# Max rows inside the score products, joined exponentials, and out rows scaled by ScalarE and GpSimd in a ViT tower

## The chip, the cores and the metric

The kernel runs on one core of one Trainium2 chip. The metric is the device time of one execution in microseconds (us). TensorE is called PE, VectorE DVE, ScalarE ACT, GpSimd POOL, SyncE SP.

## The reference, cut to what matters

Eight images of 3x256x256 become 8x256x256. Each passes a gray sum and two 3x3 edge filters, then attention and a feed-forward layer with residuals. The attention, 16 heads of 16 over 256 tokens, is what the change touches:

```python
q = (x @ Wq + bq).reshape(Bb, Nn, H, D)
k = (x @ Wk + bk).reshape(Bb, Nn, H, D)
v = (x @ Wv + bv).reshape(Bb, Nn, H, D)
q = jnp.einsum('bnhe,ei->bnhi', q, Wp)
k = jnp.einsum('bnhe,ei->bnhi', k, Wp)
scores = jnp.einsum('bnhi,bmhi->bnhm', q, k) / math.sqrt(D)
attn = jax.nn.softmax(scores, axis=-1)
out = jnp.einsum('bnhm,bmhe->bnhe', attn, v).reshape(Bb, Nn, E)
```

## The kernel before, in words

All products are made of high and low parts of the operands, so that a float32 product becomes three products. First comes the filter and q, k, v stage (turns `tok`, `xt`, `qkv` over four pairs of images, `PAIRS`). The parts of q and k go to DRAM (`store_qk`, L423) and come back stacked, three rows for each of the 16 of a head, 48 rows (`SPLIT`) for each of two heads, at partitions 0 and 64 (`load_qk`, L429, twelve loads for each half of a pair).

Then comes the attention loop over 64 slots (`SLOTS`); a slot is a unit of two heads of one image, eight slots make an image (batch). Its order is written out by hand on each engine:

- PE (L1475 to L1496): `scores_by_query` (Q, L1298) for the slot `AHEAD` = 10 later, into the ring; `scores_by_key` (K, L1312) for this slot; in odd slots also `attend` (A, L1339) for the four heads two and three slots back, 16 products into one bank. Even slots issue Q before K, odd ones K before Q. Behind A stand the transposes `neg` (L1360) and `out_rows` (L1368), in the slots that `neg_after` (L310) and `out_after` (L318) give.
- DVE: `largest` (L918) reduces the two banks that Q wrote to the negated maximum of each query; `scale_out` (L928) takes the reciprocal of the sums and scales the attention of an out entry.
- POOL (L763 to L784): `split_max` (L642) splits the maxima into a high and a low part; `add_attention` (L656) adds the scaled attention to the hidden rows; and, in the slots of the list `spare`, one step of the preparation of the feed-forward weights (`w1_step`, `w2_step`) or of the second normalisation (`normalise`).
- ACT: `exp_head` (L1130) twice a slot, `copy_av` (L1146) in odd slots, `neg_rows` (L1139) copies the transposed maxima to `negrow`.

The ring is three PSUM banks. Its `entries` are, in PE's order, the two heads of each Q, the neg entries and the out entries; entry n uses bank n mod 3 and must wait until entry n - 3 has been drained (`wait_room`, L376). Q waits for both its banks before its first product.

K first writes the negated maximum to a bank by a product of `negrow` with a 0/1 matrix `pick` (L1330, one of 512 columns for each head) and adds the scores of keys on top (L1335, four of 256 columns). ACT's exponential of that bank, 128x512 for one head, goes to `probs`. Before the loop the first ten Qs are issued among the qkv turns (`HEAD_AT`, L306).

```python
if n >= 4:
    eng.wait_ge(s_exp, n - 2)
for v in range(2):
    rows = slice(HALF * v, HALF * v + SPLIT)
    eng.matmul(p2[(n + v) % 4]..., pick[rows, ...]..., negrow[rows, u // 4]..., start=True, stop=False)
```

After the loop the feed-forward stage runs (`fc1`, `fc2`, `silu`, `y_low`).

Of the kernel before, what the change touches and what calls it, by code (L numbers as in the profile page):

```python
# [5 lines left out]
def vit_tower_kernel(nc, x, scharr, Wq, bq, Wk, bk, Wv, bv, Wp, ln_gamma, ln_beta,  # L6
# [9 lines left out]
    ALU = mybir.AluOpType  # L16
# [27 lines left out]
    AHEAD = 10  # L44
    GROUPS = B * 4
    XBUF = 4
    PBUF = 11
    OBUF = 6
# [32 lines left out]
    pick = at("pick", 18.5, [P, 4], fp32r)  # L81
    picked = at("picked", 18.5625, [P, 4], fp32)
# [37 lines left out]
    masks = at("masks", 141.25, [P, 3, HALF], fp32)  # L120

# [22 lines left out]
    otr_b = at("otr_b", 65, [P, 2, N], fp32)  # L144
# [14 lines left out]
    yf = at("yf", 57, [P, 2, COLS], fp32)  # L159
    osb = at("osb", 61, [P, 2, COLS], fp32)  # L160
# [3 lines left out]
    qk_dram = nc.dram_tensor("qk_parts", [PAIRS, 2, 2, E, COLS], fp32).ap()  # L164
# [9 lines left out]
    with ctx:  # L174
# [3 lines left out]
        bank = [ctx.enter_context(nc.psum_tensor(f"bank{r}", [P, COLS], fp32)) for r in range(8)]  # L178
        p2 = bank[3:7]
        av = bank[7]  # L180
# [17 lines left out]
        s_pick = sem("pick_ready")  # L198
# [101 lines left out]
        def freed(key):  # L300
# [6 lines left out]
                   ("qkv", 3, 0): 6, ("qkv", 3, 1): 7, ("qkv", 3, 3): 8, ("qkv", 3, 4): 9}  # L307
        NEG_AT = {("qkv", 2, 5): 0}

        def neg_after(s):  # L310

            b, i = s // UNITS, s % UNITS
            if s == 1:
                return (0, 1)
            if i in (3, 7) and b + 1 < B:
                return (b + 1, i // 4)

        def out_after(s):  # L318

            b, i = s // UNITS - 1, s % UNITS  # L320
            if b >= 0 and i in ((3, 5) if b < B - 1 else (3, 4)):
                return (b, i // 4 if b == B - 1 else (i - 3) // 2)
# [29 lines left out]
        drained = {key: n for n, key in enumerate(key for key in entries if key[0] != "neg")}  # L352
# [17 lines left out]
        def wait_drained(eng, key):  # L370
            if key[0] == "neg":
                eng.wait_ge(s_neg, 2 * key[1] + key[2] + 1)
            else:
                eng.wait_ge(s_done, drained[key] + 1)

        def wait_room(eng, *keys):  # L376

            used = sorted((before[key] for key in keys if before[key]), key=lambda key: entry[key])
            for kind in (True, False):
                last = [key for key in used if (key[0] == "neg") == kind][-1:]  # L380
                if last:
                    wait_drained(eng, last[0])
# [30 lines left out]
        def _(eng):  # L413
# [9 lines left out]
            def store_qk(p, i):  # L423
                op, m = QKV[i]
                wait_read(eng, ("qkv", p, i))
                for part, src in enumerate((qk_h, qk_l)):
                    eng.dma_start(qk_dram[p, op, part, m * P:(m + 1) * P, :], src[:, i, :].bitcast(fp32)).then_inc(s_store[i], 16)

            def load_qk(p, m, k):  # L429

                r = p % 2
                op, slot, v = k // 6, k // 2 % 3, k % 2
                part = ((0, 1, 0), (0, 0, 1))[op][slot]
                dst = (qs, ks)[op]
                first = HALF * v + slot
                src = qk_dram[p, op, part, m * P:(m + 1) * P, :].rearrange("(u v d) t -> v d u t", v=2, d=D)[v]
                eng.dma_start(dst[first:first + SPLIT - 2:3, r, m * 4:(m + 1) * 4, :].bitcast(fp32), src).then_inc(s_load[r][m], 16)
# [48 lines left out]
            for m in range(KE):  # L486
                stored(0, m)
                for k in range(12):
                    load_qk(0, m, k)
            for i in range(4):  # L490
                store_qk(1, i)
# [4 lines left out]
            eng.wait_ge(s_wvready, 1)  # L496
            stored(1, 0)
            for k in range(12):
# [4 lines left out]
            for k in range(12):  # L503
                load_qk(1, 1, k)
            for i in range(4):
                store_qk(3, i)

# [3 lines left out]
            for part in range(4):  # L511
                load_ffn(0, part)

            for s in range(SLOTS):
                for p in (2, 3):
                    first = UNITS * (2 * p - 3) + 4
                    for m in range(KE):
                        k = s - first - 4 * m
                        if 0 <= k < 4:
# [3 lines left out]
                            for i in range(3 * k, 3 * k + 3):  # L523
# [17 lines left out]
        def _(eng):  # L541
# [65 lines left out]
            link(eng.memset(negsplit[:], 0.0))  # L607

# [184 lines left out]
        def _(eng):  # L793
# [134 lines left out]
            def scale_out(b, t):  # L928
# [4 lines left out]
                link(eng.reciprocal(recip[:, t], v[:, :, D]))  # L933
                if u >= 2:
                    eng.wait_ge(s_h2, u - 1)
                eng.tensor_tensor(att[:, u % 2, :].rearrange("p (h d) -> p h d", d=D), v[:, :, 0:D],  # L936
# [87 lines left out]
            eng.wait_ge(s_ident, 1)  # L1024
            link(eng.tensor_reduce(picked[:], ident[:].rearrange("p (v c r u) -> p u v c r", v=2, c=8, r=2)[:, :, :, 0], AX.XY, ALU.add))
            eng.tensor_copy(pick[:], picked[:]).then_inc(s_pick, 1)  # L1026

            for s in range(END):  # L1030
# [4 lines left out]
                if out_after(s):  # L1035
                    if out_after(s)[0] == B - 1:
                        y_low(out_after(s)[1])
# [22 lines left out]
        def _(eng):  # L1060
# [69 lines left out]
            def exp_head(n):  # L1130
                eng.wait_ge(s_p2, n // 2 + 1)
                if n == 0:

                    eng.wait_ge(s_gray, B)
                if n >= PBUF:
                    eng.wait_ge(s_av, (n - PBUF) // 4 + 1)
                eng.activation(probs[:, n % PBUF], p2[n % 4][:, :], ACT.Exp).then_inc(s_exp, 1)  # L1137

            def neg_rows(b, half):  # L1139
                key = ("neg", b, half)  # L1140
                wait_entry(eng, key)
                if b >= 1:
                    eng.wait_ge(s_p2, UNITS * (b - 1) + 4 * (half + 1))
                eng.activation(negrow[:, half], entry_bank(key)[0:NCOL, 0:N], ACT.Copy).then_inc(s_neg, 1)

# [388 lines left out]
```

## Time and profile before

| | |
|---|---|
| median of two runs | 295.14 us (295.04 to 295.24) |
| the profiled execution | 295.12 us |
| its span, first to last instruction | 293.4 us |
| attention loop, first K to first fc2 | 91.14 to 201.25 us |
| granted PE clock | 1.00 |

The span is what the trace covers; some 1.7 us lie outside it. A row of a timeline gives the start from the span's beginning, the duration, engine, line, instruction, tiles and, in brackets, how long the engine had been idle and what released it. Durations of instructions that are pipelined overlap, so what one more of them costs is read from start to start.

### The profile page before, as it was taken

The numbers are of one execution on the slowest core, as the hardware profiler recorded it, in microseconds if no ns is written. First come the engines' busy times: TensorE is split into PE (matmuls) and PEld (weight loads), VectorE is DVE, ScalarE is ACT, GpSimd is POOL, SyncE is SP. The second block draws the span as 40 slices with busy tenths as digits, with TensorE's granted clock in tenths as the row PEclk, the third lists the DMA queues.
The fourth block names the chain that finished last, engine by engine and source line by source line (L and its number), as shares of the span: only waits on it lengthen the run. The fifth ranks groups of instructions, "written<-read, shape, count | busy, mean of one in ns | idle before, by whom it ended". The sixth has DMA issues, their size and how long they took to land.

```text
span 293.4 us, 6337 instructions
## 1 busy us (share of the span) xinstructions
PE 278.5 (95%) x2336; PEld 216.5 (74%) x2336; DVE 205.5 (70%) x394; ACT 173.1 (59%) x330; POOL 145.3 (50%) x286
## 2 busy tenths in 40 slices
PE   5999787999998999999999999999999999999996
PEld 5876657786876666666666665668998899989985
DVE  7659899469988888888898886717926724632323
ACT  2457987855323886777777786786343354434450
POOL 7894488111100028592768655086589399400000
PEclk9999999999999999999999999999999999999999
DMA  6968658998989706776680000000001000200202
GB/s 203 310 196 244 164 181 263 188 273 256 320 229 351 249 31 165 187 206 213 176 180 5 0 2 1 2 3 0 2 0 59 16 0 11 64 0 0 74 0 72
DMA packets 27310, 35.90 MB, mean 122 GB/s; under 512 B 5184, under 2 KB 16272, under 8 KB 27280
## 3 DMA queue, kind: packets, MB, share of 16 engines
q1 hardware_dynamic: 27184, 35.43, 42.0%
q8 instruction: 18, 0.29, 0.4%
q10 hardware_dynamic: 96, 0.07, 0.1%
q14 instruction: 12, 0.10, 0.1%
HBM read 24.42 MB, written 10.49 MB: 119 GB/s over the span
## 4 chain that ended last, share of the span: by engine, by line
PE 70%; DVE 10%; ACT 6%; issue 5%; POOL 4%; DMA 3%; ACTq 1%; SPq 1%; DVEq 0%; POOLq 0%
PE bank L1227 35%; PE bank L1355 9%; PE bank L1307 9%; PE bank L1330 5%; PE bank L1335 4%; DVE negmax L925 4%; PE bank L1373 3%; DMA halo_x<-in_x 2%; PE bank L1365 2%; PE bank L1244 2%; PE bank L1381 1%; ACTq L401 1%; ACT absd L1104 1%; ACT hid L1101 1%; POOL rstd L639 1%
## 5 line engine op out<-in xcount | busy, mean ns | idle before, releaser
L925 DVE TENSOR_REDUCE negmax<-bank 128x2 f32<-128x512 f32 x128 | 82.0, 683 | 6.9 <-PE bank L1307 6.5
L1137 ACT ACTIVATE probs<-bank 128x512 f32<-128x512 f32 x128 | 66.3, 602 | 30.6 <-PE bank L1335 30.6
L979 DVE TENSOR_TENSOR y_l<-yf,y_h 128x512 fp32r<-128x512 f32 x32 | 24.1, 754 | 38.6 <-ACT yf L1163 38.5
L1160 ACT ACTIVATE y_h<-bank,b1col 128x512 fp32r<-128x512 f32 x32 | 22.0, 689 | 47.7 <-PE bank L1227 47.6
L1227 PE MATMUL bank<-w_h,y_h 128*128 128x256 f32 x128 | 36.8, 288 | 0.4 <-DVE osb L987 0.4
L1227 PE MATMUL bank<-w_l,y_h 128*128 128x256 f32 x128 | 36.2, 282 | 0.0
L1227 PE MATMUL bank<-w_h,y_l 128*128 128x256 f32 x128 | 36.1, 282 | 0.0
L1355 PE MATMUL bank<-probs,vals 128*32 128x256 f32 x512 | 34.3, 385 | 0.0
L1307 PE MATMUL bank<-ks,qs 48*128 48x256 f32 x256 | 32.1, 328 | 1.8 <-DVE negmax L925 0.9
L1307 PEld LDWEIGHTS bank<-ks,qs 48*128 48x128 f32 x256 | 19.3, 184 | 15.9 <-DVE negmax L925 7.6
L1330 PE MATMUL bank<-negrow,pick 48*128 48x512 f32 x128 | 26.1, 404 | 0.6 <-DVE pick L1026 0.6
L650 POOL TENSOR_SCALAR negsplit<-negmax 128x8 fp32r<-128x8 f32 x32 | 5.9, 204 | 41.3 <-DVE negmax L925 37.3
L1335 PEld LDWEIGHTS bank<-qs,ks 48*128 48x128 f32 x256 | 24.2, 184 | 2.7
L1227 PEld LDWEIGHTS bank<-w_h,y_h 128*128 128x128 f32 x128 | 24.4, 190 | 1.9 <-DVE y_l L979 0.8
L1227 PE MATMUL bank<-nt_h,w_h 128*128 128x512 f32 x64 | 25.8, 402 | 0.0
L1335 PE MATMUL bank<-qs,ks 48*128 48x256 f32 x256 | 25.5, 276 | 0.0
L1227 PE MATMUL bank<-nt_h,w_l 128*128 128x512 f32 x64 | 25.3, 395 | 0.0
L1227 PE MATMUL bank<-nt_l,w_h 128*128 128x512 f32 x64 | 25.0, 390 | 0.0
L1227 PEld LDWEIGHTS bank<-w_h,y_l 128*128 128x128 f32 x128 | 24.4, 191 | 0.7
L660 POOL TENSOR_TENSOR hid<-hid,att 128x256 f32<-128x256 f32 x16 | 12.1, 755 | 25.5 <-DVE att L936 25.4
L1227 PEld LDWEIGHTS bank<-w_l,y_h 128*128 128x128 f32 x128 | 24.4, 190 | 0.0
L1163 ACT ACTIVATE yf<-bank,b1col 128x512 f32<-128x512 f32 x32 | 21.8, 682 | 0.0
(164 smaller groups left out, 598.3 us busy)
## 6 DMA issues: line engine op xcount, KB each, us to landing
xr<-in_x SPq DMA_DIRECT2D x8, 768.0 KB, 7.3
qs<-qk_parts SPq DMA_DIRECT2D x48, 128.0 KB, 3.4
ks<-qk_parts SPq DMA_DIRECT2D x48, 128.0 KB, 3.5
qk_parts<-qk_h SPq DMA_DIRECT2D x16, 256.0 KB, 3.4
qk_parts<-qk_l SPq DMA_DIRECT2D x16, 256.0 KB, 3.8
wraw<-in_L_ffn_fc_q SPq DMA_DIRECT2D x4, 512.0 KB, 4.1
wscale<-in_L_ffn_fc_scales SPq DMA_DIRECT2D x4, 512.0 KB, 7.5
out<-osb SPq DMA_DIRECT2D x16, 128.0 KB, 1.8
```

Of the source, the lines that this page charges most:

```text
L660: eng.tensor_tensor(h, h, att[:, u % 2, :], ALU.add).then_inc(s_h2, 1)
L925: eng.tensor_reduce(negmax[:, b % 2, u, v], entry_bank(key)[:, :].rearrange("p (t k) -> p t k", t=NT), AX.X, ALU.max, negate=True).then_in ...
L979: eng.tensor_tensor(y_l[:, p % 2, f], yf[:, n % 2], y_h[:, p % 2, f].bitcast(fp32), ALU.subtract).then_inc(s_y, 1)
L1137: eng.activation(probs[:, n % PBUF], p2[n % 4][:, :], ACT.Exp).then_inc(s_exp, 1)
L1160: eng.activation(y_h[:, p % 2, f], src, ACT.Silu, bias=b1col[:, f:f + 1])
L1163: eng.activation(yf[:, n % 2], src, ACT.Silu, bias=b1col[:, f:f + 1]).then_inc(s_silu, 1)
L1227: ins = eng.matmul(dst, l, r, start=first and i == 0, stop=i == len(steps) - 1 and not more_after)
L1307: ins = eng.matmul(entry_bank(("head", k, v))[:, t * N:(t + 1) * N], qs[rows, r, u, c + t * P:c + (t + 1) * P], ks[rows, r, u, c:c + N], s ...
L1330: eng.matmul(p2[(n + v) % 4][:, :].rearrange("p (t n) -> p t n", t=NT), pick[rows, u % 4:u % 4 + 1].broadcast_to([SPLIT, P]), negrow[rows, ...
L1335: ins = eng.matmul(p2[(n + v) % 4][:, t * N:(t + 1) * N], ks[rows, r, u, c + t * P:c + (t + 1) * P], qs[rows, r, u, c:c + N], start=False, ...
L1355: ins = eng.matmul(av[OROWS * j:OROWS * (j + 1), 0:N], vals[:, b, t, h * VW:h * VW + OROWS], probs[:, (4 * G + j) % PBUF, t * N:(t + 1) * ...
L1373: ins = eng.transpose(entry_bank(key)[:, g * P:(g + 1) * P], otr_of(4 * b + g)[:, t * P:(t + 1) * P], ident[:])
```

## The change

Five things are done together.

1. The split maxima become two more rows of the stacks (`PARTS` = 2, 50 rows a head): `negrow` is stored to DRAM (`store_max`) and loaded into rows 48 and 49 of `qs` (`load_max`); the same rows of `ks` are filled with ones (`stack_ones`). The pick products are gone, and K is four products of 256 columns.
2. `exp_slot` makes the exponentials of both heads of a slot in one instruction of 128x1024, from two adjoining banks.
3. For all images but the last, an out entry is copied by ACT (`copy_out`, 128x512) and POOL's `add_attention` raises the sums to the power -1 (128x16), scales (128x256) and adds. DVE's `scale_out` remains for the last image.
4. `AHEAD` is 12; two more Qs go among the qkv turns. neg moves from slots 3 and 7 to 1 and 5 of each eight, the split from 1 and 5 to 0 and 4, out from 3 and 5 to 3 and 7.
5. The loads of a half of a pair are eight instead of twelve, with the same bytes.

```diff
-    AHEAD = 10
+    AHEAD = 12
...
         def neg_after(s):
             b, i = s // UNITS, s % UNITS
-            if s == 1:
-                return (0, 1)
-            if i in (3, 7) and b + 1 < B:
+            if s >= 0 and i in (1, 5) and b + 1 < B:
                 return (b + 1, i // 4)
         def out_after(s):
             b, i = s // UNITS - 1, s % UNITS
-            if b >= 0 and i in ((3, 5) if b < B - 1 else (3, 4)):
-                return (b, i // 4 if b == B - 1 else (i - 3) // 2)
+            if b >= 0 and i in ((3, 7) if b < B - 1 else (3, 4)):
+                return (b, i // 4)
...
+            def store_max(b, half):
+                eng.wait_ge(s_neg, 2 * b + half + 1)
+                eng.dma_start(neg_dram[b, half], negrow[0:MROWS, half].bitcast(fp32)).then_inc(s_negst[half], 16)
+            def load_max(b, half):
+                r, c = (b // 2) % 2, (b % 2) * N
+                eng.wait_ge(s_negst[half], 16 * (b + 1))
+                for v in range(2):
+                    first = HALF * v + SPLIT
+                    src = neg_dram[b, half, HALF * v:HALF * v + 4 * PARTS].rearrange("(a u) n -> a u n", a=PARTS)
+                    eng.dma_start(qs[first:first + PARTS, r, 4 * half:4 * half + 4, c:c + N].bitcast(fp32), src).then_inc(s_maxrow[half], 16)
...
             for s in range(SLOTS):
+                if neg_after(s - 1):
+                    store_max(*neg_after(s - 1))
+                if neg_after(s - 3):
+                    load_max(*neg_after(s - 3))
...
             def add_attention(b, t):
                 u = NT * b + t
                 wait_drained(eng, ("out", b, t))
+                if b < B - 1:
+                    v = out_s[:, u % 2].rearrange("p (h r) -> p h r", r=OROWS)
+                    link(eng.tensor_tensor(recip[:, t], v[:, :, D], mone[:], ALU.pow))
+                    link(eng.tensor_tensor(att[:, u % 2, :].rearrange("p (h d) -> p h d", d=D), v[:, :, 0:D],
+                                           recip[:, t].unsqueeze(2).broadcast_to([P, HEADS, D]), ALU.mult))
...
             for s in range(END):
                 b = s // UNITS
-                if s % UNITS == 1 and b + 1 < B:
-                    split_max(b + 1, 0)
-                if s % UNITS == 5 and b + 1 < B:
-                    split_max(b + 1, 1)
+                if s % UNITS in (0, 4) and b + 1 < B:
+                    split_max(b + 1, s % UNITS // 4)
                 if out_after(s):
                     add_attention(*out_after(s))
...
+            def copy_out(b, t):
+                u = NT * b + t
+                wait_entry(eng, ("out", b, t))
+                if u >= 2:
+                    eng.wait_ge(s_h2, u - 1)
+                eng.activation(out_s[:, u % 2], entry_bank(("out", b, t))[:, :], ACT.Copy).then_inc(s_oc, 1)
...
             for s in range(SLOTS):
-                exp_head(2 * s)
-                exp_head(2 * s + 1)
+                exp_slot(s)
                 if s % 2 == 1 and 3 <= s < SLOTS - 1:
                     copy_av((s - 3) // 2)
                 if neg_after(s):
                     neg_rows(*neg_after(s))
+                if out_after(s):
+                    copy_out(*out_after(s))
...
                 if u % 4 == 0:
-                    wait_drained(eng, ("neg", b, u // 4))
+                    eng.wait_ge(s_maxrow[u // 4], 32 * (b + 1))
...
-                if n >= 4:
-                    eng.wait_ge(s_exp, n - 2)
-                for v in range(2):
-                    rows = slice(HALF * v, HALF * v + SPLIT)
-                    eng.matmul(p2[(n + v) % 4][:, :].rearrange("p (t n) -> p t n", t=NT), pick[rows, u % 4:u % 4 + 1].broadcast_to([SPLIT, P]),
-                               negrow[rows, u // 4].unsqueeze(1).broadcast_to([SPLIT, NT, N]), start=True, stop=False)
+                if s >= 2:
+                    eng.wait_ge(s_exp, s - 1)
                 for t in range(NT):
                     for v in range(2):
-                        rows = slice(HALF * v, HALF * v + SPLIT)
-                        ins = eng.matmul(p2[(n + v) % 4][:, t * N:(t + 1) * N], ks[rows, r, u, c + t * P:c + (t + 1) * P],
-                                         qs[rows, r, u, c:c + N], start=False, stop=t == NT - 1)
+                        rows = slice(HALF * v, HALF * v + STACK)
+                        ins = eng.matmul(p2[s % 2][:, v, t * N:(t + 1) * N], ks[rows, r, u, c + t * P:c + (t + 1) * P],
+                                         qs[rows, r, u, c:c + N], start=True, stop=True)
```

## Rows read from the trace of the kernel before

**Rows 1.** The page's first part: busy us, share of the span, instructions of each engine.

```profile
PE 278.5 (95%) x2336; PEld 216.5 (74%) x2336; DVE 205.5 (70%) x394; ACT 173.1 (59%) x330; POOL 145.3 (50%) x286
```

**Rows 2.** The chain that ended last: start, us, what.

```profile
91.14 0.50 PE bank L1330 x2
...
93.95 0.50 PE bank L1307 x4
...
109.72 0.50 PE bank L1307 x4
...
122.96 0.50 PE bank L1307 x4
```

**Rows 3.** Window of eight slots: busy us of each engine, granted clock, DMA share, GB/s.

```profile
109.72:122.96 13.24, 13.15 (x157) 8.70 (x158) 11.46 (x21) 10.06 (x22) 9.96 (x16) 1.00 0.69 173
```

**Rows 4.** Timeline of PE, one pair of slots and the next one's second Q.

```profile
116.02 0.43 PE L1365 MATMUL bank<-ident,negsplit 128*112 128x128 f32 x2
116.46 0.50 PE L1307 MATMUL bank<-ks,qs 48*128 48x256 f32 x4
116.80 0.39 PE L1330 MATMUL bank<-negrow,pick 48*128 48x512 f32 x2
117.03 0.40 PE L1335 MATMUL bank<-qs,ks 48*128 48x256 f32 x4
...
117.84 0.50 PE L1307 MATMUL bank<-ks,qs 48*128 48x256 f32 x4
118.27 1.07 PE L1355 MATMUL bank<-probs,vals 128*32 128x256 f32 x16
119.27 0.50 PE L1307 MATMUL bank<-ks,qs 48*128 48x256 f32 x4
...
120.62 0.50 PE L1307 MATMUL bank<-ks,qs 48*128 48x256 f32 x4
```

**Rows 5.** Timeline of DVE, the same two pairs.

```profile
117.00 2.63 DVE L925 TENSOR_REDUCE negmax<-bank 128x2 f32<-128x512 f32 x4 [0.59 <-PE bank L1307]
119.87 2.57 DVE L925 TENSOR_REDUCE negmax<-bank 128x2 f32<-128x512 f32 x4 [0.24 <-PE bank L1307]
```

**Rows 6.** Groups and lines: busy, mean ns; or min/median/max ns.

```profile
L1120 ACT ACTIVATE xt_h<-bank 128x512 fp32r<-128x512 f32 x8 | 4.3, 595 | 1.2 <-PE bank L1272 1.1
...
L653 POOL TENSOR_TENSOR negsplit<-negmax,negsplit 128x8 f32<-128x8 f32 x32 | 5.8, 206 | 1.3
...
L639 POOL TENSOR_TENSOR rstd<-vareps,mhalf x8: 698/702/1137, 25.1 to 67.8; 128x2 f32<-128x2 f32 x8
...
L668 POOL TENSOR_TENSOR rstd<-vareps,mhalf x4: 1019/1019/1298, 169.1 to 231.8; 128x4 f32<-128x4 f32 x4
```

**Rows 7.** SP's timeline (issues), and DMA issues: KB each, median us to landing.

```profile
83.60 3.78 SPq L437 DMA_DIRECT2D ks<-qk_parts  x6
...
qk_parts<-qk_h SPq DMA_DIRECT2D x16, 256.0 KB, 3.4
...
out<-osb SPq DMA_DIRECT2D x16, 128.0 KB, 1.8
```

**Rows 8.** Timeline of all engines, from DVE's scaling of an out entry through POOL's split.

```profile
110.01 0.42 DVE L936 TENSOR_TENSOR att<-bank,recip 128x256 f32<-128x256 f32 x1
...
110.58 0.73 POOL L660 TENSOR_TENSOR hid<-hid,att 128x256 f32<-128x256 f32 x1 [1.79 <-DVE att L936]
...
111.28 2.63 POOL L710 TENSOR_TENSOR w1full<-w1full,wscale 128x512 f32<-128x512 f32 x2
...
113.99 0.37 POOL L650 TENSOR_SCALAR negsplit<-negmax 128x8 fp32r<-128x8 f32 x2
...
114.44 0.36 POOL L653 TENSOR_TENSOR negsplit<-negmax,negsplit 128x8 f32<-128x8 f32 x2
```

**Rows 9.** Timeline of POOL, two steps of the second normalisation.

```profile
170.18 0.20 POOL L670 TENSOR_TENSOR share<-rstd 128x4 f32<-128x4 f32 x1
170.46 0.20 POOL L671 TENSOR_TENSOR share<-share,mv 128x4 f32<-128x4 f32 x1
...
178.12 2.30 POOL L682 TENSOR_SCALAR n<-hid,nmean,rboth 128x256 f32<-128x256 f32 x4
```

More of the change, by code:

```diff
@@ L176, in sem @@
             return ctx.enter_context(nc.semaphore(name))
-        bank = [ctx.enter_context(nc.psum_tensor(f"bank{r}", [P, COLS], fp32)) for r in range(8)]
-        p2 = bank[3:7]
-        av = bank[7]
+        bank = [ctx.enter_context(nc.psum_tensor(f"bank{r}", [P, COLS], fp32)) for r in range(3)]
+        p2 = [ctx.enter_context(nc.psum_tensor(f"slot{r}", [P, 2, COLS], fp32)) for r in range(2)]
+        bank += [p2[r][:, v] for r in range(2) for v in range(2)]
+        av = ctx.enter_context(nc.psum_tensor("av", [P, COLS], fp32))
+        bank.append(av)
         s_scharr = sem("scharr_loaded")
@@ L350, in vit_tower_kernel, with taken_by_scalar @@
         assert len(entry) == len(entries)
-        drained = {key: n for n, key in enumerate(key for key in entries if key[0] != "neg")}
+        def taken_by_scalar(key):
+            return key[0] == "neg" or key[0] == "out" and key[1] < B - 1
+        drained = {key: n for n, key in enumerate(key for key in entries if not taken_by_scalar(key))}
         ebank, before, held = {}, {}, {}
@@ L378, in wait_room @@
             used = sorted((before[key] for key in keys if before[key]), key=lambda key: entry[key])
-            for kind in (True, False):
-                last = [key for key in used if (key[0] == "neg") == kind][-1:]
+            for kind in ("neg", "out", None):
+                last = [key for key in used if (key[0] if taken_by_scalar(key) else None) == kind][-1:]
                 if last:
@@ L434, in load_qk @@
                 dst = (qs, ks)[op]
-                first = HALF * v + slot
-                src = qk_dram[p, op, part, m * P:(m + 1) * P, :].rearrange("(u v d) t -> v d u t", v=2, d=D)[v]
-                eng.dma_start(dst[first:first + SPLIT - 2:3, r, m * 4:(m + 1) * 4, :].bitcast(fp32), src).then_inc(s_load[r][m], 16)
+                rows = qk_dram[p, op, m * P:(m + 1) * P]
+                if k // 2 % 2 == 0:
+                    first, last = HALF * v, HALF * v + 2 * D
+                    src = rows.rearrange("(u v d) a t -> v (d a) u t", v=2, d=D)[v]
+                else:
+                    first, last = HALF * v + 2 * D, HALF * v + 3 * D
+                    src = rows[:, 1 - op].rearrange("(u v d) t -> v d u t", v=2, d=D)[v]
@@ new lines, in load_qk, with stack_ones @@
+                eng.dma_start(dst[first:last, r, m * 4:(m + 1) * 4, :].bitcast(fp32), src).then_inc(s_load[r][m], 16)
+            def stack_ones(r):
+                eng.wait_ge(s_ones[0], 1)
+                for v in range(2):
+                    first = HALF * v + SPLIT
+                    eng.dma_start(ks[first:first + PARTS, r].rearrange("p u (b n) -> p (u b) n", n=N).bitcast(fp32),
+                                  ones[:].unsqueeze(1).broadcast_to([PARTS, 2 * UNITS, N])).then_inc(s_ones[1 + r], 16)
@@ L487, in _ @@
                 stored(0, m)
-                for k in range(12):
+                for k in range(LOADS):
                     load_qk(0, m, k)
+            stack_ones(0)
             for i in range(4):
@@ L496, in _ @@
             eng.wait_ge(s_wvready, 1)
+            stack_ones(1)
             stored(1, 0)
-            for k in range(12):
+            for k in range(LOADS):
                 load_qk(1, 0, k)
@@ L502, in _ @@
             stored(1, 1)
-            for k in range(12):
+            for k in range(LOADS):
                 load_qk(1, 1, k)
-            for i in range(4):
+            store_max(0, 0)
+            for i in range(2):
                 store_qk(3, i)
+            load_max(0, 0)
+            for i in range(2, 4):
+                store_qk(3, i)
+            store_max(0, 1)
             wait_filled(eng, ("qkv", PAIRS - 1, 0))
@@ L510, in _ @@
                 eng.wait_ge(s_store[i], 32 * PAIRS)
-            for part in range(4):
+            for part in range(2):
+                load_ffn(0, part)
+            load_max(0, 1)
+            for part in range(2, 4):
                 load_ffn(0, part)
             for s in range(SLOTS):
+                if neg_after(s - 1):
+                    store_max(*neg_after(s - 1))
+                if neg_after(s - 3):
+                    load_max(*neg_after(s - 3))
                 for p in (2, 3):
@@ L1392, in fc1 @@
                     elif n == 2:
[L1393 removed]
+                        eng.wait_ge(s_exp, SLOTS)
                     else:
```

80 lines of the change are left out of this document (46 added, 34 removed).

## The prediction

> **What bounds the kernel now.** The engine totals come first [rows 1]: PE is busy for 95% of the span and no other engine is near it. The change works almost wholly in the attention loop, so the windows and the chain of waits are read there next. Eight slots take 13.24 us (chain, 109.72 to 122.96) [rows 2]; in them PE is busy 13.15 us, DVE 11.46, ACT 10.06, POOL 9.96, at granted clock 1.00 [rows 3]. That looks like a kernel bound by PE, and a change that takes instructions from PE looks right. The timeline shows a second bound right below it. I call the stretch from one even slot's Q (query scores) to the next a pair: Q K K Q A, then the neg or out transposes. The pair at 116.46 lasts 2.81 us with PE never idle [rows 4]; its first Q yields to DVE 0.54 us later (reduction at 117.00), four reductions then take 2.57 to 2.63 us, 0.64 apiece [rows 5], and a Q that waits for a reduction starts 0.75 us after that reduction began (119.87 to 120.62) [rows 4, 5].
>
> **The change part by part.**
>
> *The two pick products go.* A pick product starts 0.23 us before the products behind it (116.80 to 117.03) [rows 4]. Two a pair make 0.47 us, 15 us over 64 slots if PE were the only bound. It isn't. The ring has three banks. In the new order every pair has exactly one neg or out entry, so five entries a pair: the second Q needs the first reduction of the first Q, and the next pair's first Q needs the last reduction of this one (its second bank is the one three entries back). From the first Q at 0: reduction at 0.54, second Q at 0.54 + 0.75 = 1.29, its first reduction at 1.83 (by its own 0.54, or behind the first two, 0.54 + 2 x 0.64 = 1.82), its second at 2.47, next pair's Q at 2.47 + 0.75 = 3.22. PE needs 1.29 + 0.43 (Q to A, 117.84 to 118.27) + 1.00 (A, 118.27 to 119.27) + 0.43 (transposes) = 3.15 [rows 4]. So a pair takes about 3.23 us with or without the pick products: PE merely idles where they were. Eight slots become 4 x 3.23 = 12.92, against 13.24: -0.32, and over the six rounds -1.9. The first ten slots (93.95 to 109.72, 15.77 us [rows 2]) become three pairs of 3.23 and two without an entry of 2 x 1.35 = 2.70: 15.1, so -0.6. The two added rows of the products lie in the idle 0.5 us.
>
> *The last ten-odd slots* have no Q any more. Twelve slots save 12 x 0.23 = 2.8 us of pick products and two Qs some 0.8; the late exponentials and the last additions can take all of it. I take -2.0, from -3.6 to 0.
>
> *Both exponentials at once, and the copy of the out rows, on ACT.* ACT is busy 10.06 us in eight slots [rows 3]. Two copies of 128x512 at 0.595 [rows 6] add 1.2; the joined exponentials can only take time off. 11.3 is under 12.9: nothing on the path. DVE's freed reciprocal and scaling were worth what the round above already counts.
>
> *The max rows through DRAM.* K of slot 0 now waits for a store and a load behind it. The store stands behind the loads of the second pair, the last of which are issued until 83.60 + 3.78 = 87.38; a store lands in 3.4 us and the load takes another such hop [rows 7]: 94.2 at the worst, against 91.14 now [rows 2]. At 1.8 us a hop (the output store) it is 91.0 and free [rows 7]. I take +2.5, from 0 to +4; the 2 x 1.28 us of DVE for two more heads before the loop lie in that wait. Later halves have three pairs for the same trip. SP issues eight loads for a half batch instead of twelve, with the same bytes, and 16 small stores and 32 small loads besides; behind the store that waits for neg stand its loads of batches 4 to 7, whose Qs come two slots sooner than now, 6 us of pairs after the last of them: I cost that at nothing, and a late load would add its lateness once for each of four halves.
>
> *The attention scaling on GpSimd, and the split behind it: the term that decides.* POOL runs in order. Now, PE takes the first split that stands behind an addition two pairs after that addition or later (out at 3, split at 5, neg at 7 of eight slots). After, add_attention of slots 3 and 7 is followed at once by the split of slots 4 and 0, and PE transposes that split (neg) at the end of the very next pair, in slots 5 and 1. PE waits in order, and behind neg stand all Qs: nothing goes on. From the end of the out transposes, POOL needs:
> - release 0.10, ACT's copy 0.60 [rows 6], release of POOL 0.15 (att ends 110.43, addition begins 110.58) [rows 8]: 0.85;
> - the power of 128x16, P. The trace has none; 128x2 takes 0.70 and 128x4 takes 1.02 (medians) [rows 6], 0.16 an element, so 1.02 + 12 x 0.16 = 2.94. Lowest plain end: 1.02, if it costs no more than four elements. Highest: four instructions of four, 4.08. I take 2.94, the line through both rows;
> - link 0.08, scaling of 128x256 as the addition's 0.74, link 0.08, addition 0.70 (110.58 to 111.28) [rows 8]: 1.60;
> - the weight step of that slot, half of 2.63, with its link 1.36 [rows 8];
> - the split, 113.99 to 114.80, 0.82, and release 0.05 [rows 8].
>
> Sum 0.85 + 2.94 + 1.60 + 1.36 + 0.87 = 7.62 us. PE would be at neg 0.04 + 1.29 + 0.43 + 1.00, about 2.78 us after those transposes. So each such pair waits 4.84 us. There are eleven (out at 11, 15, ... 51, neg two slots on). At slot 27 there is no weight step (-1.36), at 47 it is three small ones of 0.285 with links (-0.5) and at 51 two of 0.58 (-0.2) [rows 9]. 11 x 4.84 - 2.06 = +51.2 us. P alone moves this from 11 x (1.02 - 2.94) = -21 to 11 x (4.08 - 2.94) = +12.5.
>
> On P there is a rule that speaks otherwise. The Trainium skill (GPSIMD Engine Reference, section 3.1) gives about 2.6 cycles an element for an ordinary two-input operation, by which sixteen elements vanish in the fixed price. The trace shows that for a subtraction of 128x8, 0.206 us [rows 6], and not for the power, which takes over three times that on a quarter of the elements.
>
> **Sum**, against the profiled execution's own 295.12 us (span 293.40 and 1.72 around it; the median of the runs is 295.14): 295.12 - 1.9 - 0.6 - 2.0 + 2.5 + 51.2 = 344.3, so **344 us**.
>
> **Rivals.**
> - *The power's price is in the instruction.* At P = 1.02 the waits shrink to 2.9 us each: 323 us. At the subtraction's 0.21 they are 2.1 each: 344.3 - 11 x 2.73 = 314. For: both rows hold a large fixed part (0.38 by the same line). Against: the 0.32 us between two and four elements. Chance 0.14 and 0.05.
> - *The array's clock falls in the waits.* The granted clock is 1.00 now, where PE is busy 13.15 of 13.24 us [rows 3]; no row shows what it does when PE stands still for 4.8 us in every 11. If it falls to the lower of its two levels (1.2 GHz), a pair's 2.7 us of PE work can double; in the waiting pair POOL hides that, in the pair behind it the 0.5 us of slack takes a part. Some 2 us a time, eleven times: up to +23, 367 us; half of them falling gives 356. The Trainium skill (TensorE: Matmul & The Clock Gate, section "HAM oscillation") describes just this: bursts with waits between them, where each burst begins at half clock. Chance 0.20.
> - *Not slower.* The place is neg in slots 1 and 5; the price is 4.84 us; it decides when POOL's 7.62 us come under 2.78, or so near that eleven waits cost less than about 8 us (0.75 each). Then 295.1 - 4.5 + 2.5 = 293 us stand, no measurable change. For it: POOL is idle a quarter of the eight slots [rows 3]. Against it: without the power, 4.68 us of rows remain, and idle time elsewhere doesn't shorten a chain in order. Chance 0.03; faster by over 2% needs the max rows' trip free as well and the tail all gained, 0.01.
>
> **How the numbers follow.** The forecast (P between 2 and 4, clock held) has 0.57. Its own range is 333 to 357. The range for all reaches down to the cheap power, 314, and up to the clock's fall in most waits, 364; outside lie the two cases of no loss (0.04) and the worst of the clock (0.05) and some of the cheapest power. A measurement of this kernel can tell about 2% from no change. Every case but the last is slower by more: faster 0.01, same 0.03, slower 0.96.
>
> **What would show it.** Right: in the waits, the neg transposes (their weight loads) behind POOL's last split instruction, about eleven times and some 4 to 5 us each; the power at 128x16 near 2.9 us; POOL busy without a gap from the out copy to the split; pairs alternating near 3.2 and 8 us; DVE and ACT idle in step with PE. The pick products gone with no shorter plain pair shows the ring step right; pairs of 2.8 with an entry in them show it wrong. K of slot 0 behind the DMA of the max rows, 0 to 4 us later, shows that step. Granted clock under 1 between 100 and 230 us shows the second rival. The prediction is wrong if neg finds its split ready, or if POOL's power on sixteen elements takes about what four take.

## The result, and the profile after

The changed kernel takes 373.89 us (median; 370.72 to 380.59) against 296.1 us of the kernel before on the same chips: 1.259 times as long [1.254, 1.264]. The prediction was 344 us, range 314 to 364: the direction and the main wait were right, the size too small by 30 us, and the time lies above the range. The profiled execution took 376.73 us and counts as one of the three slow runs of twelve, but its granted clock, 0.877, lies within the 0.867 to 0.890 of the nine fast ones.

The page of the changed kernel, its engine totals, the granted clock in 40 slices (0 and up, of 374.7 us), and two of its groups. Against [rows 1] PE is busy 22 us longer with 128 instructions fewer, and POOL 51 us longer.

```profile
PE 300.9 (80%) x2208; PEld 224.7 (60%) x2208; DVE 197.3 (53%) x364; ACT 180.6 (48%) x280; POOL 196.0 (52%) x316
...
PEclk9998989999699688678557867886998999999999
...
L1430 PE MATMUL bank<-ident,negsplit 128*112 128x128 f32 x30 | 8.5, 379 | 46.6 <-POOL negsplit L713 46.6
...
L721 POOL TENSOR_TENSOR recip<-out_s,mone 128x16 f32<-128x16 f32 x14 | 40.8, 2916 | 56.9 <-ACT out_s L1211 56.8
```

PE's fewer instructions take longer because the clock is low in the slices 10 to 27, from 94 to 262 us, in which the attention loop lies. PE stood 46.6 us in front of the neg transposes, all of it for POOL's split. The timeline of PE shows one such wait and the pair behind it; it answers to [rows 4]:

```profile
117.42 0.50 PE L1376 MATMUL bank<-ks,qs 48*128 48x256 f32 x4
117.76 0.64 PE L1400 MATMUL slot<-qs,ks 50*128 50x256 f32 x8
...
119.29 1.07 PE L1420 MATMUL av<-probs,vals 128*32 128x256 f32 x16
124.94 0.65 PE L1430 MATMUL bank<-ident,negsplit 128*112 128x128 f32 x2 [4.58 <-POOL negsplit L713]
125.52 0.79 PE L1376 MATMUL bank<-ks,qs 48*128 48x256 f32 x4
126.11 1.05 PE L1400 MATMUL slot<-qs,ks 50*128 50x256 f32 x8
...
127.92 1.93 PE L1420 MATMUL av<-probs,vals 128*32 128x256 f32 x16
...
130.65 0.51 PE L1376 MATMUL bank<-ks,qs 48*128 48x256 f32 x4
```

The waiting pair lasts 8.10 us (117.42 to 125.52). The one behind it lasts 5.13 (125.52 to 130.65), and its own instructions are longer: 1.93 us for A instead of 1.07, 1.05 for K instead of 0.64; the granted clock is 0.52 in it, and 0.50 while A runs (127.92 to 129.78). What POOL did in that wait, by its timeline:

```profile
118.28 2.91 POOL L721 TENSOR_TENSOR recip<-out_s,mone 128x16 f32<-128x16 f32 x1 [4.71 <-ACT out_s L1211]
121.26 0.62 POOL L722 TENSOR_TENSOR att<-out_s,recip 128x256 f32<-128x256 f32 x1
121.96 0.72 POOL L725 TENSOR_TENSOR hid<-hid,att 128x256 f32<-128x256 f32 x1
122.64 1.26 POOL L775 TENSOR_TENSOR w1full<-w1full,wscale 128x512 f32<-128x512 f32 x1
123.99 0.37 POOL L710 TENSOR_SCALAR negsplit<-negmax 128x8 fp32r<-128x8 f32 x2
124.44 0.36 POOL L713 TENSOR_TENSOR negsplit<-negmax,negsplit 128x8 f32<-128x8 f32 x2
```

No gap from the out copy to the split: the chain that the prediction wrote down, item by item. Two more places cost time. The first K of the attention loop, in PE's timeline, stands at 97.75 instead of 91.14 [rows 2]:

```profile
97.75 1.22 PE L1400 MATMUL slot<-qs,ks 50*128 50x256 f32 x8 [2.63 <-DMA qs<-max_parts]
```

and the chain that ended last goes there through the store of the max rows, 11.24 us from issue to landing, and the load behind it:

```profile
83.52 11.24 DMA max_parts<-negrow
...
95.45 2.05 DMA qs<-max_parts
```

In the feed-forward, the timeline of all engines shows that the last batch's scaling (on DVE still) and PE's transposes behind it wait for a power that POOL began at 278.12, when all exponentials were long done (the last ends at 270.88):

```profile
278.12 2.91 POOL L721 TENSOR_TENSOR recip<-out_s,mone 128x16 f32<-128x16 f32 x1
...
282.62 0.26 DVE L998 RECIPROCAL recip<-bank 128x16 f32<-128x16 f32 x1 [6.61 <-POOL hid L725]
...
283.40 0.66 PE L1446 MATMUL bank<-ident,n 128*128 128x128 f32 x4 [4.48 <-DVE att L999]
```

Where the 81.3 us between the two spans (293.4 and 374.7) lie, by PE's timelines: 6.6 up to the first K; 1.1 from there to the Q that slot 12 issues (109.72 before, 117.42 after); 67.2 from there to the first second-layer product of the feed-forward (201.00 before, where the table of the kernel before has 201.25; 275.86 after); 6.4 behind it. Of the 67.2, 46.6 are the waits. The nine pairs behind a wait that reach from a Q to the next pair's Q last 5.01 to 5.31 us, mean 5.24, against 3.39 for the pair at full clock ahead of them (114.03 to 117.42): nine times 1.85 is 16.7. 3.9 are left, in which lie the last two bursts behind waits (A 1.77 and 1.93 us) and whatever else the loop's end lost.

### The profile page after: what moved, and what is told of

Read it like the earlier page. It is cut to its first block, busy times and chain, and to the rows that moved or that the text cites. A ratio compares the mean times of both kernels' runs of the same rounds, so it can differ in the third digit from the quotient of the medians.

```text
span 374.7 us, 6007 instructions
## 1 busy us (share of the span) xinstructions
PE 300.9 (80%) x2208; PEld 224.7 (60%) x2208; DVE 197.3 (53%) x364; ACT 180.6 (48%) x280; POOL 196.0 (52%) x316
## 4 chain that ended last, share of the span: by engine, by line
PE 49%; POOL 25%; DMA 6%; issue 6%; ACT 5%; SPq 4%; DVE 4%; ACTq 1%; POOLq 0%; DVEq 0%
PE slot L1296 13%; POOL recip L721 10%; PE av L1420 7%; PE bank L1296 7%; PE bank L1376 5%; PE av L1296 4%; PE slot L1400 3%; PE bank L1438 3%; DMA max_parts<-negrow 3%; POOL hid L725 2%; POOL att L722 2%; PE bank L1430 2%; SPq L459 2%; ACT out_s L1211 2%; DMA halo_x<-in_x 2%
## 5 line engine op out<-in xcount | busy, mean ns | idle before, releaser
L1196 ACT ACTIVATE probs<-slot 128x1024 f32<-128x1024 f32 x64 | 62.2, 1021 | 22.3 <-PE slot L1400 21.7
L721 POOL TENSOR_TENSOR recip<-out_s,mone 128x16 f32<-128x16 f32 x14 | 40.8, 2916 | 56.9 <-ACT out_s L1211 56.8
L1430 PE MATMUL bank<-ident,negsplit 128*112 128x128 f32 x30 | 8.5, 379 | 46.6 <-POOL negsplit L713 46.6
L1420 PE MATMUL av<-probs,vals 128*32 128x256 f32 x512 | 44.5, 477 | 0.0
L1227 ACT ACTIVATE y_h<-bank,b1col 128x512 fp32r<-128x512 f32 x22 | 15.1, 689 | 38.7 <-PE bank L1296 38.7
L1400 PE MATMUL slot<-qs,ks 50*128 50x256 f32 x256 | 27.7, 345 | 2.6 <-DMA qs<-max_parts 2.6
L1296 PE MATMUL slot<-w_h,y_h 128*128 128x256 f32 x96 | 28.1, 293 | 0.4 <-DVE osb L1050 0.4
L1296 PE MATMUL slot<-w_l,y_h 128*128 128x256 f32 x96 | 27.5, 287 | 0.0
L1296 PE MATMUL slot<-w_h,y_l 128*128 128x256 f32 x96 | 27.5, 286 | 0.0
L1400 PEld LDWEIGHTS slot<-qs,ks 50*128 50x128 f32 x256 | 23.5, 248 | 5.3 <-issue 4.8
L1296 PEld LDWEIGHTS slot<-w_h,y_l 128*128 128x128 f32 x96 | 18.6, 194 | 0.7
L1296 PEld LDWEIGHTS slot<-w_l,y_h 128*128 128x128 f32 x96 | 18.7, 194 | 0.0
```

The source lines that it names most:

```text
L721: link(eng.tensor_tensor(recip[:, t], v[:, :, D], mone[:], ALU.pow))
L1196: eng.activation(probs[:, n % PBUF:n % PBUF + 2].rearrange("p v n -> p (v n)"), p2[s % 2][:].rearrange("p v n -> p (v n)"), ACT.Exp).then_ ...
L1227: eng.activation(y_h[:, p % 2, f], src, ACT.Silu, bias=b1col[:, f:f + 1])
L1296: ins = eng.matmul(dst, l, r, start=first and i == 0, stop=i == len(steps) - 1 and not more_after)
L1400: ins = eng.matmul(p2[s % 2][:, v, t * N:(t + 1) * N], ks[rows, r, u, c + t * P:c + (t + 1) * P], qs[rows, r, u, c:c + N], start=True, sto ...
L1420: ins = eng.matmul(av[OROWS * j:OROWS * (j + 1), 0:N], vals[:, b, t, h * VW:h * VW + OROWS], probs[:, (4 * G + j) % PBUF, t * N:(t + 1) * ...
```

## The experiments

**The addition after the split.** POOL takes the addition (with power and scaling) of an out entry one slot later, so that the split stands ahead of it.

```diff
-                if out_after(s):
-                    add_attention(*out_after(s))
+                if s >= 1 and s - 1 < SLOTS and out_after(s - 1):
+                    add_attention(*out_after(s - 1))
+                if s >= SLOTS and out_after(s):
+                    add_attention(*out_after(s))
```

> Only POOL's order is changed: the split of a slot goes ahead of the power, scaling and addition of the out entry before it. Theory (the split stands behind the addition in POOL's order, and the clock falls in each of these waits): the eleven waits of 4.6 us and the 1.9 us that each pair behind them loses to the clock go, 374 - 11 x 6.5 = 302; in the four rounds with weight steps POOL has some 17.8 us of work for 13 us of slots, which brings back up to 18 us: 302 to 320, near 312. Rival (the new order in itself, max rows through DRAM, joined exponentials or five ring entries a pair, is what costs): all of these stay, so 365 to 375.

Measured: 319.84 us, ratio to before 1.081 [1.071, 1.090], at the upper end of the theory's range; 54 us of the loss are gone by POOL's order alone, and the rival falls. Of the 24.7 us that are left between its span (318.1) and that of before, 20.8 lie in the loop, and there POOL's amount of work shows. Window of this kernel from 115 to 135 us (busy us of PE, PEld, DVE, ACT, POOL; clock; DMA):

```profile
115.00:135.00 20.00, 15.83 (x178) 10.10 (x178) 13.32 (x21) 14.11 (x21) 19.18 (x21) 0.93 0.87 169
```

POOL is busy 19.18 of 20 us. In its timeline two powers of following out entries start 8.88 us apart with nothing idle between them (123.22 and 132.10), where two pairs need 6.75 in the kernel with both edits below: in this stretch POOL has become the bound. Six neg transposes still wait for it, up to 2.20 us and 8.8 in all.

**The clock kept up in the waits.** 30 idle transposes ahead of each wait at neg.

```diff
+                if b >= 2 and (b, half) != (2, 0):
+                    keep_busy(30, entry_bank(key))
                 eng.wait_ge(s_split, 2 * b + half + 1)
```

> The waits stay, but PE makes 30 idle transposes into the neg entry's own bank in each of them, some 3.9 us of 4.6. Theory (the pair behind each wait is long because the array's clock has fallen): granted clock near 1 in the loop, pairs behind the waits 3.2 to 3.4 us instead of 5.1, 374 - 11 x 1.9 = 353 (348 to 358). Rival (that pair is long because DVE and ACT must fill up again after the wait): no change, 372 to 376, or longer if the transposes outlast the waits.

Measured: 357.55 us (one run), 16 below the changed kernel, with POOL's chain as long as before. Its PE timeline, the idle transposes in the first wait and the pair behind it:

```profile
119.52 3.50 PE L1331 MATMUL bank<-ident 128*128 128x128 f32 x30
124.08 0.43 PE L1432 MATMUL bank<-ident,negsplit 128*112 128x128 f32 x2 [1.06 <-POOL negsplit L713]
124.44 0.50 PE L1376 MATMUL bank<-ks,qs 48*128 48x256 f32 x4
...
126.24 1.07 PE L1420 MATMUL av<-probs,vals 128*32 128x256 f32 x16
...
127.83 0.51 PE L1376 MATMUL bank<-ks,qs 48*128 48x256 f32 x4
```

3.39 us instead of 5.13. So the second loss is the array's clock and no further wait. Between the two profiles the stretch from the first K to the first second-layer product is 17.2 us shorter (160.96 against 178.11). Another 2.2 us lie ahead of the first K and are not the waits' doing: in the changed kernel's profile the clock also fell once at 52 us, behind a wait of 1.92 us for DVE, and the first Q came at 67.54; here it came at 65.01, as before. That early fall is no part of the change: in the profile of the kernel before without its pick products, below, the first Q comes at 67.38.

**The power made cheap.** A product in its place; its value is another, its place and operands the same.

```diff
-                    link(eng.tensor_tensor(recip[:, t], v[:, :, D], mone[:], ALU.pow))
+                    link(eng.tensor_tensor(recip[:, t], v[:, :, D], mone[:], ALU.mult))
```

> The power of 128x16 is a product of the same shape; the reciprocal is left out, so the attention is scaled by the sums and not by one over them. Theory (POOL's chain from the out copy to the split sets the wait, each of its terms at full weight): the instruction takes 0.2 to 0.25 instead of 2.92 us, each of eleven waits is 2.7 us shorter (1.9 left): 374 - 30 = 344 if the clock falls in waits of 1.9 us as it does in those of 4.6, 323 if it holds. Rival (POOL's amount of work over eight slots, not the chain, is the bound): 374 - 14 x 2.7 = 336 in the rounds with weight steps only, some 355 in all.

Measured: 333.59 us (one run), between the theory's 323 and 344, and the trace says why. The product takes 0.25 us, nine waits are left, 0.35 to 1.93 us and the last 2.99, and behind some of them the clock falls and behind others not. Its PE timeline, two waits and A of the pair behind each:

```profile
130.07 0.40 PE L1430 MATMUL bank<-ident,negsplit 128*112 128x128 f32 x2 [1.80 <-POOL negsplit L713]
...
132.50 1.93 PE L1420 MATMUL av<-probs,vals 128*32 128x256 f32 x16
...
179.87 0.41 PE L1430 MATMUL bank<-ident,negsplit 128*112 128x128 f32 x2 [1.56 <-POOL negsplit L713]
...
182.01 1.07 PE L1420 MATMUL av<-probs,vals 128*32 128x256 f32 x16
```

The rival's lower end, 336, is near too, but POOL is busy only 11.58 of the 20 us from 115 to 135: its amount of work is not the bound here. Even with a product's price for the power, the change loses some 38 us.

**The scaling back on DVE**, everything else as changed:

```diff
-            return key[0] == "neg" or key[0] == "out" and key[1] < B - 1
+            return key[0] == "neg"
...
-                    link(eng.tensor_tensor(recip[:, t], v[:, :, D], mone[:], ALU.pow))
-                    link(eng.tensor_tensor(att[:, u % 2, :].rearrange("p (h d) -> p h d", d=D), v[:, :, 0:D],
-                                           recip[:, t].unsqueeze(2).broadcast_to([P, HEADS, D]), ALU.mult))
...
-                if out_after(s) and out_after(s)[0] == B - 1:
-                    y_low(out_after(s)[1])
+                if out_after(s):
+                    if out_after(s)[0] == B - 1:
+                        y_low(out_after(s)[1])
                     scale_out(*out_after(s))
...
-                if out_after(s):
-                    copy_out(*out_after(s))
```

> Part 3 of the change is undone: DVE takes the reciprocal and scales from the bank as before, POOL only adds; order and slots stay. Theory: from the out transposes 0.97 to POOL's start, then 0.70 + 1.36 + 0.87 = 3.9 against 2.78, a wait of 1.1 us at eleven places, clock near 1, the 4.5 us wait of the feed-forward stage's start gone: 374 - 11 x 3.7 - 11 x 1.9 - 6 + 3 = 309 (303 to 315). Rival (the rest of the change costs most): 350 or more.

Measured: 316.86 us (one run), 2 above the upper end. Eight waits are left in front of neg, 0.3 to 2.1 us, 8.1 in all, and the clock isn't back at 1.00. Two waits in its PE timeline with A of the pair behind each, and its window of 115 to 135 us:

```profile
122.31 0.40 PE L1424 MATMUL bank<-ident,negsplit 128*112 128x128 f32 x2 [1.01 <-POOL negsplit L713]
...
124.45 1.07 PE L1414 MATMUL av<-probs,vals 128*32 128x256 f32 x16
...
129.91 0.40 PE L1424 MATMUL bank<-ident,negsplit 128*112 128x128 f32 x2 [0.89 <-POOL negsplit L713]
...
132.51 1.93 PE L1414 MATMUL av<-probs,vals 128*32 128x256 f32 x16
```

```profile
115.00:135.00 20.00, 16.32 (x175) 10.15 (x176) 14.05 (x24) 12.71 (x18) 9.88 (x16) 0.89 0.76 161
```

Behind the longer of these two waits the clock held, behind the shorter one it fell: the length of one wait alone does not decide it. Of the 21.7 us between this span (315.1) and that of before, 6.0 lie ahead of the first K (97.19; the early fall of the clock is in this profile too) and 15.7 in the loop.

**The kernel before without its pick products** (so the maxima are not subtracted there):

```diff
-                for v in range(2):
-                    rows = slice(HALF * v, HALF * v + SPLIT)
-                    eng.matmul(p2[(n + v) % 4][:, :].rearrange("p (t n) -> p t n", t=NT), pick[rows, u % 4:u % 4 + 1].broadcast_to([SPLIT, P]),
-                               negrow[rows, u // 4].unsqueeze(1).broadcast_to([SPLIT, NT, N]), start=True, stop=False)
...
-                                         qs[rows, r, u, c:c + N], start=False, stop=t == NT - 1)
+                                         qs[rows, r, u, c:c + N], start=True, stop=True)
```

> The kernel before without its 128 pick products; the maxima are not taken off the scores, all else stays. Theory (the ring ties Q to DVE's reductions, so that products taken from PE leave PE idle in the same pair): pairs with a neg or out entry keep their 3.2 to 3.7 us, a plain pair goes from 2.81 to 2.7, the last twelve slots gain 1 to 2 us: 1 to 4 us under the kernel before, and as much as 10 us over it if the clock falls in the idle time that is left. Rival (PE's 95% is the bound, each pick product is worth its 0.23 us a slot): 15 us under it.

Measured: 295.18 against 297.08 us, ratio 0.992 [0.989, 0.996], within the theory's 1 to 4 us, and the rival with its 15 us falls. 128 instructions of PE are gone and a round of eight slots takes 13.25 us (111.71 to 124.96), against 13.24 [rows 3]. Its PE timeline shows PE idle where they were, in front of the second Q:

```profile
111.71 0.50 PE L1307 MATMUL bank<-ks,qs 48*128 48x256 f32 x4
112.05 0.63 PE L1331 MATMUL bank<-qs,ks 48*128 48x256 f32 x8
113.08 0.50 PE L1307 MATMUL bank<-ks,qs 48*128 48x256 f32 x4 [0.40 <-DVE negmax L925]
...
124.96 0.50 PE L1307 MATMUL bank<-ks,qs 48*128 48x256 f32 x4
```

So the rounds gain nothing from what the change takes from PE: the pick products' part of its 13.15 busy us [rows 3] lay beside DVE's reductions. Most of the gain lies in the last slots, which issue no Q: from the last Q to the first second-layer product it is 21.5 us (179.95 to 201.44) against 23.1 before (177.90 to 201.00).

**Both: DVE scales, and the addition stands behind the split.** The two edits of the first and the fourth experiment together.

> Parts taken together: DVE takes the reciprocal and scales as before, and POOL's split goes ahead of the addition of the out entry before it. Theory: the eleven waits of 0.9 to 1.0 us of the kernel where DVE scales are gone, and with them some of the clock's falls: 317 - 11 to 317 - 16, so 301 to 306. What is left over 296 is the later first K (5 us) and the clock where PE idles behind DVE. Rival (the order on POOL no longer matters once DVE scales): 315 to 318.

Measured: 299.76 against 297.08 us, ratio 1.0055 [1.0015, 1.0094], a little under the range. No neg transpose waits for POOL any more, and the clock stays up. Its window of 115 to 135 us, and its PE timeline from one even Q to the next but one:

```profile
115.00:135.00 20.00, 17.53 (x210) 10.84 (x210) 16.95 (x31) 14.68 (x22) 14.79 (x25) 1.00 0.94 207
```

```profile
110.25 0.51 PE L1372 MATMUL bank<-ks,qs 48*128 48x256 f32 x4
...
111.62 0.51 PE L1372 MATMUL bank<-ks,qs 48*128 48x256 f32 x4 [0.39 <-DVE negmax L985]
112.06 1.07 PE L1416 MATMUL av<-probs,vals 128*32 128x256 f32 x16
113.06 0.66 PE L1434 MATMUL bank<-ident,otr_a 128*128 128x128 f32 x4
113.65 0.50 PE L1372 MATMUL bank<-ks,qs 48*128 48x256 f32 x4
...
117.00 0.50 PE L1372 MATMUL bank<-ks,qs 48*128 48x256 f32 x4
```

Pairs of 3.40 and 3.35 us, 13.50 for eight slots. Of the 78 us that the change lost, about 75 are gone with these two edits of POOL's chain in front of the split; either alone left 21 to 24.

**The idle before second Qs filled** with three idle transposes, on top of the version with both edits.

```diff
+                if k % 2 == 1 and k >= AHEAD + 1:
+                    wait_room(eng, ("head", k, 0))
+                    keep_busy(3, entry_bank(("head", k, 0)))
                 wait_room(eng, ("head", k, 0), ("head", k, 1))
```

> As the kernel where DVE scales and the split goes first, with three idle transposes before each second Q of a pair, into the bank of that Q that is free early, where PE waits 0.39 to 0.50 us for DVE. Theory (the pick products' place, left idle, costs the clock): granted clock 0.98 or more in the loop, no pair of 3.8 us or longer, 4 to 8 us under the kernel without them, 296 to 300. Rival (the clock's falls cost nothing where DVE sets the pace): the same time within 1 us, or longer by what the transposes outlast the wait.

Measured: 300.59 us, ratio to before 1.012 [1.007, 1.017]: no gain. The clock was at 1.00 in that loop already, with 0.4 to 0.5 us of idle in each pair.

**The first max rows by ScalarE's queue**, on the version with both edits.

```diff
-            store_max(0, 0)
...
-            load_max(0, 0)
...
                 if p == PAIRS - 1:
                     neg_rows(0, 0)
+                    store_max(eng, 0, 0)
...
             neg_rows(0, 1)
+            load_max(eng, 0, 0)
```

> As the kernel where DVE scales and the split goes first, but the store and load of the first half image's max rows are issued on ACT's queue; SP's stores of k and q no longer stand behind the wait for them. Theory (the store lands late, 7 to 11 us, because it stands behind the second pair's loads in SP's queue): it lands within 4 us, first K 2 to 3 us earlier, 2 to 3 us under the kernel without this. Rival (the 16 DMA engines are full there, so that the queue doesn't matter): the landing stays at 7 us or more, no gain.

Measured: 298.91 us, ratio 1.006 [1.001, 1.011]: no gain that can be told from its parent's 1.0055. The timelines of ACT and PE:

```profile
79.06 0.36 ACTq L430 DMA_DIRECT2D max_parts<-negrow  x1
...
87.97 0.38 ACT L1198 ACTIVATE negrow<-slot 112x256 fp32r<-112x256 f32 x1 [0.46 <-PE slot L1424]
87.98 1.30 ACTq L439 DMA_DIRECT2D qs<-max_parts  x2
...
95.16 0.74 PE L1394 MATMUL slot<-qs,ks 50*128 50x256 f32 x8 [1.02 <-DMA qs<-max_parts]
```

The store leaves early; when it lands, the trace doesn't show. In this edit the load stands behind ScalarE's next neg copy at 87.97. It is still issued 3 us earlier than in the version with both edits (87.98 against 91.02), and yet the first K waits for it until 95.16, against 93.93 there: 6 to 7 us for the load. The DMA engines are full in that time (their share by the window view is 1.08 from 88 to 91 us and 1.05 from 91 to 94), and the second half's store, issued by SP at 90.18, takes 8.38 us. That speaks for the rival, that the queue doesn't matter where the engines are full; the theory of SP's queue found no support. Whether the trip would be short with fewer other transfers in that time was not tried.

**The stacked max rows and the joined exponentials alone**: DVE scales, and heads, negs, outs and splits stand in the slots of the kernel before.

```diff
-    AHEAD = 12
+    AHEAD = 10
...
-            if s >= 0 and i in (1, 5) and b + 1 < B:
+            if s >= 0 and i in (3, 7) and b + 1 < B:
...
-            if b >= 0 and i in ((3, 7) if b < B - 1 else (3, 4)):
+            if b >= 0 and i in ((3, 5) if b < B - 1 else (3, 4)):
...
-                if s % UNITS in (0, 4) and b + 1 < B:
+                if s % UNITS in (1, 5) and b + 1 < B:
```

> The max rows as stacked rows through DRAM and the joined exponentials alone: DVE scales, scores ten slots ahead, and the heads, negs, outs and POOL's splits of the loop in the slots of the kernel before (the neg of the second half batch still comes before the loop). Theory (a round of eight slots is bounded by the ring of banks and DVE, so the 128 pick products buy nothing there, and all that is left of part one is the trip of the max rows before the first K): rounds of 13.2 us as before, the first K 1 to 4 us after the 91.1 of before, the last slots up to 2 us shorter: 293 to 299, ratio 0.993 to 1.012. Rival (the pick products were on the path and only the new slots of neg, out and split hide the gain): rounds near 12.5, 289 to 291.

Measured: 302.26 against 297.45 us, ratio 1.015 [1.008, 1.021], 3 above the upper end. The rival falls, and the theory missed a place: two rows of its PE timeline, the first K and one of four later ones that wait.

```profile
94.63 1.02 PE L1394 MATMUL slot<-qs,ks 50*128 50x256 f32 x8 [3.61 <-DMA qs<-max_parts]
...
129.28 0.74 PE L1394 MATMUL slot<-qs,ks 50*128 50x256 f32 x8 [1.75 <-DMA qs<-max_parts]
```

8.5 us of PE wait for the max rows, 4.9 of them in the loop: with neg at slot 3 or 7, the trip has five slots, and the store alone took 4.45 us from issue to landing (120.97), with SP's loads of the next batches around it. So neg two slots sooner, which the scores twelve slots ahead allow, does serve a purpose: it pays for the trip. But it only pays for it; what the joined exponentials do by themselves was not tried, and no version here that computes the whole is faster than the kernel before.

## Why the prediction was wrong in size and right in its main wait

*POOL's chain, the deciding term: right.* P was 2.92 us where the line through two rows gave 2.94, the waiting pair 8.10 us where 2.78 + 4.84 with the transposes of 0.45 gave 8.07, eleven waits came, and they summed to 46.6 us, not 51.2. The version with both edits shows the cause from the other side. The Trainium skill (GPSIMD Engine Reference, section 3.1) prices an ordinary two-input operation at 2.6 cycles an element; the product of the same shape, 0.25 us, is not against such a rule, the power is.

*The step that failed: "the clock held", at 0.57, and its rival at 0.20.* The prediction wrote that a pair behind a wait would take 3.23 us, and priced the other case at "some 2 us a time, eleven times". It took 5.24 in the mean, 1.85 above a pair at full clock, behind every wait: some 17 us in the nine pairs that can be measured so. The price was right and the chance too small. [rows 3] had no wait in it, and I took "no row shows it" as a reason to leave the clock alone; it is only a reason to keep both ends, and the range stopped at "the clock's fall in most waits", 364, with all other terms at their middle. The Trainium skill (TensorE: Matmul & The Clock Gate, section "HAM oscillation") describes bursts that begin slow behind every wait, and the trace agrees: A took 1.77 to 1.93 us behind each of the eleven waits, and 1.07 in most pairs that end in one.

*Mis-sized terms.* With the clock kept, 357.55 us are still 13 above the forecast. In that kernel's profile 1.9 of them lie ahead of the first K (95.52, +4.4 where +2.5 stood), 4.4 between the first K and the first second-layer product (160.96 us, +51.1 where +46.7 stood), and 6.9 behind it (99.3 against 92.4).
- The max rows' trip: first K +6.6 us, not +2.5 with a bound of +4. 2.5 of it lie ahead of the first Q and were not there in most of the experiments. The rest is just over the bound: the prediction gave the store the 3.4 us of [rows 7], a median, and it took 11.24, with the DMA engines full (share 1.05 to 1.09 from 82 to 94 us). In the version with both edits the first K came at 93.93, +2.8; other kernels with the same order up to there had it at 94.08 to 97.20, and in three of them it stood behind DVE and not behind the max rows. So the term's size is that of a profile, not of the trip alone.
- Feed-forward: +6.4 (+6.9 with the clock kept), in the sum at nothing. The prediction let POOL's chain end with the last neg; it ends with the last addition, for which DVE and PE waited 6.61 and 4.48 us, and the clock fell once more behind that.
- The ring step: that the pick products were not the bound is shown (13.24 us with them, 13.25 without), the size was not right. Pairs take 3.35 to 3.40 us, not 3.23, since the second Q starts 1.37 to 1.47 us after the first, not 1.29, and the out transposes take 0.59, where the prediction used neg's 0.43. A round is 13.50, slower than before by 0.26 where -0.32 stood; over six rounds 3.5 us. The ten slots ahead of them (2 to 11) take 16.00 us there (97.65 to 113.65), and 15.77 in the changed kernel, where 15.1 stood.
- The last slots' -2.0: of about the right size for the pick products, whose going saved 1.6 us there in the fifth experiment; in the changed kernel itself it is not separated. In the version with both edits the stretch from first K to the first second-layer product takes 109.03 us against 109.86, though its rounds are longer, so some gain is there.

The power's cheap price (0.14 and 0.05) is ruled out by its own row, and "not slower" (0.03) needed all of the edits that the sixth experiment makes.

## What to carry to other kernels

Before an operation is moved to an engine that has time to spare, follow what stands behind it in that engine's order, to the instruction that the bounding engine waits for: POOL was half idle, and 7.5 us in front of a split that was due in 2.8 cost 47 us of waits. Add to each new wait of TensorE the price of the burst behind it at half clock, from the rows of one pair. And instructions taken from an engine that is busy 99% of a round gain nothing where a second bound lies right below it: look at the dependency chain around the banks first. What shortening that chain would give was not tried here.

## What the runs showed of the hardware

- GpSimd's power costs by the element: 0.70, 1.02 and 2.92 us for two, four and sixteen elements a partition, while a product of sixteen took 0.25 in the same place.
- TensorE's granted clock fell to half (A 1.93 us instead of 1.07) behind all eleven waits of 2.88 to 5.66 us in the changed kernel, and behind 1.80 us at 130.07 but not behind 1.56 at 179.87 in the kernel with the cheap power. Shorter waits can do it too: where DVE scales, it fell behind 0.89 us at 129.91 and not behind 1.01 at 122.31, with a mean of 0.89 from 115 to 135 us. Idle times of 0.4 to 0.5 us in each pair left 1.00 in the version with both edits.
- The first store of the max rows, issued by SP behind its many loads while the DMA engines were full (share 1.05 to 1.09 in the changed kernel), landed 9.4 to 11.2 us later in six profiles; five stores in the loop of the last experiment landed in 3.4 to 4.8.
